# Pairing the units of two products on TensorE: two of the first, then up, down, up, down

**Profile.** The page is one execution under the profiler, slowest core; times in us unless marked ns, Lnnn a source line. Parts: engine busy times, 40 slices in busy tenths (PEclk is TensorE's granted clock), DMA queues, the critical chain, the costliest instruction groups (busy, mean ns, idle before and its releaser), DMA issues.

```text
span 312.1 us, 5294 instructions
## 1 busy us (share of the span) xinstructions
PE 300.0 (96%) x2176; PEld 236.0 (76%) x2176; DVE 136.5 (44%) x141; ACT 179.9 (58%) x208; POOL 123.4 (40%) x104
## 2 busy tenths in 40 slices
PE   0999999999999999999999999999999999999994
PEld 0999999999977788777788777788777788444441
DVE  2738365576265234652237442264442241333431
ACT  4655474584786444766437566464566442677661
POOL 2000023068434325643356421565433451477733
PEclk9999999999999999999999999999999999999999
DMA  6999999889987884769865595875434431466522
GB/s 195 396 422 423 422 416 356 317 300 370 399 327 244 311 294 149 257 235 341 292 224 196 197 356 184 279 268 196 169 113 124 134 120 50 129 194 206 179 103 101
DMA packets 23207, 77.94 MB, mean 250 GB/s; under 512 B 2832, under 2 KB 11024, under 8 KB 18192
## 3 DMA queue, kind: packets, MB, share of 16 engines
q1 hardware_dynamic: 6480, 43.39, 37.4%
q0 software_dynamic: 7712, 25.18, 23.1%
q10 hardware_dynamic: 8992, 9.05, 8.3%
HBM read 60.82 MB, written 16.78 MB: 249 GB/s over the span
## 4 chain that ended last, share of the span: by engine, by line
PE 96%; DMA 1%; POOL 1%; SPq 1%; issue 0%; DVE 0%; ACT 0%; POOLq 0%; DVEq 0%
PE ps_y L423 20%; PE ps_y L424 19%; PE ps_y L425 19%; PE ps_dn L457 19%; PE ps_up L440 7%; PE ps_up L443 5%; PE ps_up L446 5%; DMA w_raw<-w 1%; POOL out_rows L207 1%; SPq L138 0%; PE ps_y L400 0%; PE ps_y L406 0%; PE ps_y L407 0%; PE ps_dn L407 0%; PE ps_dn L406 0%
## 5 line engine op out<-in xcount | busy, mean ns | idle before, releaser
L423 PE MATMUL ps_y<-x_hi,w_hi 128*128 128x256 f32 x496 | 142.7, 288 | 0.0
L424 PE MATMUL ps_y<-x_lo,w_hi 128*128 128x256 f32 x496 | 140.6, 283 | 0.0
L425 PE MATMUL ps_y<-x_hi,w_lo 128*128 128x256 f32 x496 | 140.5, 283 | 0.0
L423 PEld LDWEIGHTS ps_y<-x_hi,w_hi 128*128 128x128 f32 x496 | 95.2, 192 | 15.8 <-issue 15.8
L424 PEld LDWEIGHTS ps_y<-x_lo,w_hi 128*128 128x128 f32 x496 | 95.3, 192 | 0.0
L425 PEld LDWEIGHTS ps_y<-x_hi,w_lo 128*128 128x128 f32 x496 | 95.3, 192 | 0.0
L328 DVE TENSOR_TENSOR w_lo<-w_raw,w_hi 128x1024 fp32r<-128x1024 f32 x62 | 73.1, 1220 | 29.3 <-ACT w_hi L236 29.2
L350 DVE TENSOR_TENSOR rows<-ps_dn,rows 128x512 f32<-128x512 f32 x32 | 22.1, 691 | 131.0 <-PE ps_dn L457 131.0
L207 POOL DMA_INDIRECT out_rows<-rows,idx x32 | 44.5, 1391 | 87.8 <-DVE rows L350 85.1
L280 ACT ACTIVATE hidden<-ps_up 128x1024 f32<-128x1024 f32 x64 | 62.0, 1021 | 21.6 <-PE ps_up L446 21.5
L257 ACT ACTIVATE y_out<-ps_y 128x512 f32<-128x512 f32 x31 | 18.5, 598 | 88.5 <-PE ps_y L425 88.5
(11 more groups left out here) (32 smaller groups left out, 96.3 us busy)
## 6 DMA issues: line engine op xcount, KB each, us to landing
w_raw<-w SPq DMA_DIRECT2D x30, 1024.0 KB, 7.1
y_rows<-y_out ACTq DMA_DIRECT2D x32, 256.0 KB, 6.1
x_raw<-x_cols SPq DMA_DIRECT2D x7, 1024.0 KB, 9.7
w_raw<-w SPq DMA_DIRECT2D x2, 512.0 KB, 7.5
hidden<-up SPq DMA_DIRECT2D x1, 1024.0 KB, 13.7
down_sb<-down SPq DMA_DIRECT2D x1, 1024.0 KB, 15.1
w_raw<-w SPq DMA_DIRECT2D x2, 384.0 KB, 5.9
rows<-x_rows,idx POOLq DMA_INDIRECT x32, 6.5
```

The source lines that it names most:

```text
L423: nc.tensor.matmul(acc, w_hi[:, ws, k, col], x_hi[:, xs, k, :], start=(k == 0), stop=False)
L424: nc.tensor.matmul(acc, w_hi[:, ws, k, col], x_lo[:, xs, k, :], start=False, stop=False)
L425: last = nc.tensor.matmul(acc, w_lo[:, ws, k, col], x_hi[:, xs, k, :], start=False, stop=(k == KT - 1))
```

**Starting point.**

| what | value |
|---|---|
| median of three runs | 315.03 us (314.4 to 315.13) |
| the profiled execution | 313.89 us, its span 312.1 us |
| TensorE matmuls | busy 300.0 us (96% of the span) |
| TensorE's only wait for another engine | 7.9 us, ahead of its first matmul, for ScalarE |
| ScalarE, VectorE, GpSimd | busy 179.9, 136.5, 123.4 us |
| the two GELUs of a unit (ScalarE) | 1.02 us each |
| the split of t, high part on ScalarE, low part on VectorE | 0.63 and 0.69 us |
| a unit's copy out (ScalarE), and its way to DRAM | 0.60 us, and 6.1 us to landing |
| the chain that ended last | PE 96%, DMA 1%, POOL 1% |

**Reference program.**

```python
w = weight[adapter_ids]                      # (8, 1024, 1024)
y = jnp.einsum('bsi,boi->bso', x, w)         # the first product
t = y.reshape(2048, 1024)[:, perm].reshape(2048, 16, 64)
t = jnp.einsum('bhd,hdm->bhm', t, up)        # up: 64 to 256 for each head
t = jax.nn.gelu(t, approximate=False)
t = jnp.einsum('bhm,hmd->bhd', t, down)      # down: 256 to 64
out = x + t.reshape(2048, 1024)[:, argsort(perm)].reshape(8, 256, 1024)
```

**Patch.** A step now has two units of the first product (2n and 2n + 1) and two feed-forward units (2n - 10 and 2n - 9). On TensorE both units of the first product come first, then up, down, up, down, each down part being that of the unit before. Feed-forward unit 0 still follows unit 11 of the first product. ScalarE and VectorE split t for both feed-forward units of a step behind the split of the weights in its first unit; in the tail they split t one unit ahead, as before. The addition of x (`add_x`) comes one unit later in VectorE's order.

```diff
@@ -37,8 +37,9 @@
 YS, TG, SS, HS, XR = 4, 6, 2, 2, 10
 
 
-SKEW = 11
-STEPS = NF + SKEW
+PAIR, SKEW = 2, 10
+STEPS = (NF + SKEW) // PAIR
+TAIL = STEPS - NL // PAIR
 UP_STEPS = (7, 8)
 UP_HEADS = FU // len(UP_STEPS)
 UP_AFTER, DOWN_AFTER = 5, 6
@@ -123,10 +124,14 @@
         block = ctx.enter_context(nc.Block(no_gpsimd_drain=True))
 
         def lora_of(n):
-            return n if n < NL else None
+            return [g for g in range(PAIR * n, PAIR * n + PAIR) if g < NL]
 
         def ffn_of(n):
-            return n - SKEW if n >= SKEW else None
+            return [f for f in range(PAIR * n - SKEW, PAIR * n - SKEW + PAIR) if 0 <= f < NF]
+
+        def t_early(f):
+
+            return NF - PAIR * TAIL <= f < NF
 
         def w_landed(g):
 
@@ -301,22 +306,21 @@
                 first_w_high(n)
 
             for n in range(STEPS):
-                g, f = lora_of(n), ffn_of(n)
-                if g is not None:
+                for g in lora_of(n):
                     if g + 1 < NL:
                         w_high(g + 1)
                     if g % LPB == 1 and g // LPB + 1 < B:
                         x_high(g // LPB + 1)
                     if g in UP_STEPS:
                         up_high(UP_STEPS.index(g))
-                if n + 1 == SKEW:
-                    t_high(0)
-                elif f is not None and f + 1 < NF:
-                    t_high(f + 1)
-                if g is not None:
+                    if g % PAIR == 0:
+                        for f in ffn_of(n):
+                            t_high(f)
                     y_copy(g)
                     y_park(g)
-                if f is not None:
+                for f in ffn_of(n):
+                    if t_early(f + 1):
+                        t_high(f + 1)
                     gelu(f)
 
         @block.vector
@@ -369,22 +373,25 @@
                 first_w_low(n)
 
             for n in range(STEPS):
-                g, f = lora_of(n), ffn_of(n)
-                if f is not None and f > 1:
-                    add_x(f - 2)
-                if g is not None:
+                for f in ffn_of(n):
+                    if f > 2:
+                        add_x(f - 3)
+                    if not lora_of(n) and f + 1 < NF:
+                        t_low(f + 1)
+                for g in lora_of(n):
                     if g + 1 < NL:
                         w_low(g + 1)
                     if g % LPB == 1 and g // LPB + 1 < B:
                         x_low(g // LPB + 1)
                     if g in UP_STEPS:
                         up_low(UP_STEPS.index(g))
-                if n + 1 == SKEW:
-                    t_low(0)
-                elif f is not None and f + 1 < NF:
-                    t_low(f + 1)
-            add_x(NF - 2)
-            add_x(NF - 1)
+                    if g % PAIR == 0:
+                        for f in ffn_of(n):
+                            t_low(f)
+                if n == STEPS - TAIL - 1:
+                    t_low(ffn_of(n)[-1] + 1)
+            for f in range(NF - 3, NF):
+                add_x(f)
 
         @block.tensor
         def _(pe):
@@ -459,12 +466,12 @@
                 last.then_inc(down_done, 1)
 
             for n in range(STEPS):
-                g, f = lora_of(n), ffn_of(n)
-                if g == 0:
-                    first_lora_unit()
-                elif g is not None:
-                    lora_unit(g)
-                if f is not None:
+                for g in lora_of(n):
+                    if g == 0:
+                        first_lora_unit()
+                    else:
+                        lora_unit(g)
+                for f in ffn_of(n):
                     up_unit(f)
                     if f > 0:
                         down_unit(f - 1)
```

**Estimate beforehand.** TensorE was taken to bound the kernel; some 10 pairs of seams at 0.19 us save 1.9 us, less 0.1 for seams from down to up, giving 313.2 us, range 312.5 to 314.2.

**Outcome.** Change in run time: +0.67%.

| | median | against before |
|---|---|---|
| before | 315.05 us | |
| changed | 316.74 us | ratio 1.0067, 95% interval 1.0045 to 1.0090 |
| profiled execution of the changed kernel | 317.43 us, its span 315.6 us | span +3.5 us |

The change made the kernel slower by 0.7%. The executions that were compared took 315.5 to 319.4 us; two slower ones, of 321.5 and 322.3 us, count in the median and not in the ratio.

A forecast was written before the change was run, and what follows sets the result against it.

The forecast's parts named there:

- TensorE bounds the kernel, so only its seams can move the time: Whole kernel: TensorE busy 300.0 of 312.1 us, so only time spent between one kind of work and another can change.
- Each double step saves one pair of seams, 0.19 us, and up behind down costs nothing more: TensorE's switches between first product and feed-forward work: some 10 pairs go, 1.9 us, less 0.1 for down to up.
- The others should keep up: ScalarE and VectorE feeding TensorE: no added wait, argued from the tail's 3.47 us steps and the first 78 us.
- "The start" stays as it is: Kernel start, like the end and the tail of 12 feed-forward units: no change in time.
- The rival: ScalarE at three chunk boundaries: late gather holds copy, GELU and TensorE about 1 us each; slower by over 0.3%: 0.04.

**Why the prediction was wrong.**

The prediction was 313.2 us (312.5 to 314.2), faster by 0.6%; measured were 316.74 us against 315.05, slower by 0.7%.

Main cause of the outcome: in the first double step that has feed-forward units (step 5), the up part of unit 1 stands directly behind that of unit 0, with nothing for TensorE to do while ScalarE copies the unit before, loads the table of Gelu (1.28 us) and runs the first half of the GELU. TensorE waited 2.2 us, then its granted clock fell from 1.00 to 0.50 (2.4 to 1.2 GHz) for 3 us, and this one place cost 4.1 us in the profile, 2.4 of it without the clock and 1.6 by the clock. The regrouping itself gave back only 1.8 us. With a unit of the first product put back between these two up parts, and all else left as changed, the kernel took 313.2 us against 316.7, and 314.8 before the change in the same session.

- **TensorE bounds the kernel, so only its seams can move the time:** the first half is right, it is busy for 95% of the span after, too. The second half is wrong: what moved the time most was a wait of 2.2 us and the clock behind it, and neither is a seam.
- **Each double step saves one pair of seams, 0.19 us, and up behind down costs nothing more:** right. Two units in a row take 11.70 us, up, down, up, down 6.92, so 18.62 us in place of 18.80, and the whole stretch behind step 5 is 1.81 us shorter (forecast: 1.8).
- **"The others should keep up"** (ScalarE and VectorE always deliver in time, a wait priced at nothing): this is the step that failed. In the first double step ScalarE did not, and TensorE waited 2.2 us for its GELU. It was argued from the tail, where each up part has a down part of 1.9 us ahead of it and the table is loaded, and from the first 78 us, where there is no GELU at all. The first feed-forward unit is neither: the loop does no down part for unit 0 (`if f > 0`), so the order there is up, up, down, and its GELU is the one with the table load. Before, that load and GELU lay under 5.9 us of the first product. With the table loaded at the start of the kernel, the two up parts still adjacent, it took 314.4 us.
- **"The start" stays as it is:** the start of the kernel does, but not that of the feed-forward units, which the sum left out.
- **The rival, a late gather that holds up copy and GELU at three chunk boundaries, with the end at 316.2 us:** that this is near the measured time is luck. It is wrong in the places, since every double step from step 6 on runs without a wait. At the first gather the mechanism is real: ScalarE waited 4.6 us for it in the changed kernel's profile. But the copy came only 0.3 us later for it there, and with the split of unit 1 moved behind the next weight split the kernel still took 317.1 us. One execution of that kernel had the gather land so late that TensorE waited 5.1 us, so a late gather can add to the slow end of the spread.
- **The clock** stood in no term. It made 2.4 us of waiting into 4.1 us of loss. Among the changed kernel's compared executions those with a mean granted clock of 1.000 took 315.5 to 316.2 us, the others 316.0 to 319.4.

The Trainium skill, "ScalarE activation tables: per-element evaluation and per-set limits", section "What a function is on this engine", puts two functions of different sets one table load of 1283 ns apart; the traces agree with 1.28 us. The Trainium skill says in "ScalarE: Activation LUTs", section "Table sets: the hidden batching unit", that copy is in every set. The kernel with the early Gelu agrees: its copies need no load of their own, and it has one table load, at 1.65 us, where the changed kernel has two, at 1.65 and 81.16 us.

**What to carry to other kernels.**

A regrouping of a software pipeline is costed in its steady state and again at its first and last step, where a part is missing: write out there what each engine has to do between producer and consumer. One-time costs (a table load, the first gather) sit in just that first step, and a slack of one unit's work that hid them is what pairing takes away. An engine that executes in order passes a late transfer on to everything behind it, so ask how late the copy behind it becomes, not how long the wait is.

**What the hardware showed.**

- The granted clock fell only after TensorE had resumed. It waited up to 83.62 us, the clock was still 0.98 in 84 to 85 us and 0.50 in 85 to 88 us, with the engine busy all the time. A wait of 1.36 us in the same place (table loaded early) left it at 1.00. Behind a longer one the fall came sooner: with the split of t for unit 1 put later, one execution waited 5.12 us, to 86.32 us, and the clock was 0.70 in 84 to 86 us, while TensorE was still idle, and 0.50 in 86 to 90 us. The Trainium skill says in "TensorE: Matmul & The Clock Gate", section "Part 1: The HAM clock gate", that "the default state is throttled, and activity releases the throttle"; the trace agrees in that the clock returned to 1.00 by 90 us while the engine stayed busy.
- Removing 1.28 us of ScalarE work (the table load) brought 2.5 us on TensorE in the stretch of the profile, 9.09 to 6.60 us, since the half-clock stretch went with it; by the medians it brought 2.4 us.
